# Token order on partitions, and the rounding and subtraction of transposed probabilities for two query blocks at a time

### What is the reference?

```python
probs = softmax(h_flat @ router_w, axis=-1)          # 4096 tokens, 8 experts
gates, idx = top_k(probs, 2)
gates = gates / gates.sum(-1, keepdims=True)
...                                                  # experts; y: their outputs, gated and summed
x = x + y
...
x = _ln(x) * (1.0 + scale) + shift
q = (x @ Wq + bq)...; k = (x @ Wk + bk)...; v = (x @ Wv + bv)...   # 8 batches, 16 heads of 16
scores = einsum('bhqd,bhkd->bhqk', q / sqrt(16), k) + attention_bias   # bias 8 x 16 x 512 x 512
scores = where(src_mask, -inf, scores)
probs = softmax(scores, axis=-1)
ctx = einsum('bhqk,bhkd->bhqd', probs, v)
x = x + (ctx @ Wo + bo)
```

### What does the change do?

Tokens p*4 + t of a batch now lie together on partition p in attention, in the mask and in the loads of the first feed-forward batch; the queries of the projections are written in that order of columns, and the bias of one head is loaded as four neighbouring rows for each partition. Slot rows and logit differences stay in SBUF instead of going through HBM, the gates of all batches are made at once, and a batch's gathers wait only for the merge that frees their buffer. The slots of a pair of batches are assigned right after its choice of experts. In attention, two PSUM tiles of two banks each take the place of four tiles of one bank; the rounding and the subtraction each run once for two units (the odd one calls them), rounding at lag 4 and subtraction at lag 5.

```diff
@@ -538,8 +534,8 @@
                     eng.dma_start(x_in[h][:], by_token(w["x"][ds(2 * i + h, 1)])).then_inc(x_loaded[h], 16)
 
                 def load_mask(i):
-                    eng.dma_start(mask_raw[:].bitcast(I32), w["mask_Bx1xSxS_bk0"][ds(2 * i, 2)]
-                                  .rearrange("b o (t p) s -> p (b o t) s", p=P)).then_inc(mask_loaded, 16)
+                    eng.dma_start(mask_raw[:].bitcast(I32).rearrange("p (b t) s -> p b (t s)", b=2), w["mask_Bx1xSxS_bk0"][ds(2 * i, 2)]
+                                  .rearrange("b o (p t) s -> p b (o t s)", p=P)).then_inc(mask_loaded, 16)
 
                 def store_y0(i, h):
                     eng.wait_ge(y0_ready, 2 * i + h + 1)
...
@@ -695,8 +680,6 @@
                 def body(i, next, after, before=True):
                     if next:
                         up(i + 1, 1)
-                    if before:
-                        count(i - 1)
                     if after:
                         for h in two:
                             turn_x(i + 2, h, free=(zT_sb, 2 * i + h + 1))
@@ -709,6 +692,7 @@
                         logits(i, h)
                     if after:
                         up(i + 2, 0)
+                    count(i)
                     if next:
                         for h in two:
                             turn_z(i + 1, h, free=(rows_sb, 2 * i + h + 1))
...
@@ -961,8 +950,7 @@
 
                 def assign(step, i):
 
-                    eng.wait_ge(gaps_stored, 16 * (i + 1))
-                    eng.tensor_tensor(gap[:], top[:, 1, :], top[:, 0, :], ALU.subtract)
+                    eng.tensor_tensor(k["gap"][:, ds(i, 1), :].rearrange("p o t -> p (o t)"), top[:, 1, :], top[:, 0, :], ALU.subtract)
                     eng.wait_ge(rank_ps, i + 1)
                     eng.sem_inc(passed_dve, 1)
                     ahead = route_bank[:, T2 * NE:2 * T2 * NE].rearrange("p (t e) -> p t e", e=NE)
...
@@ -982,21 +970,19 @@
                         if next:
                             add_residual(step, i + 1, h)
                         time_moments(step, i, h)
-                    if before:
-                        assign(step, i - 1)
                     for h in two:
                         style(step, i, h)
                     if next:
                         for h in two:
                             first_affine(step, i + 1, h)
                     choose(step, i)
+                    assign(step, i)
 
                 eng.memset(zeros[:], 0.0).then_inc(zeroed, 1)
                 for h in two:
                     eng.memset(hidT[h][A0:A0 + 1, :], 1.0)
                 eng.memset(chosen[:, T2, :], 0.0)
                 eng.tensor_copy(base[:], k["region"][:, 0, :]).then_inc(constants, 1)
...
@@ -1299,7 +1284,7 @@
 
 
 def head_bias(w, head):
-    return w["fside_Bx16xSxS_0"].rearrange("b h (t p) s -> (b h) p t s", p=P)[ds(head, 1)].rearrange("o p t s -> (o p) t s")
+    return w["fside_Bx16xSxS_0"].rearrange("b h (p t) s -> (b h) p t s", p=P)[ds(head, 1)].rearrange("o p t s -> (o p) t s")
 
 
 def stage_qkv(nc, w, k):
...
@@ -1427,28 +1404,28 @@
 
             @block.gpsimd
             def _(eng):
-                def gather(i, h, tiles):
-                    if tiles.start == 0:
-                        eng.wait_ge(slots_loaded[h], 16 * (i + 1))
-                        eng.sem_inc(passed_pool, 1)
+                def gather(b, tiles):
+
+                    if tiles.start == 0 and b >= 2:
+                        eng.wait_ge(summed, b - 1)
                     for t in tiles:
                         for j in two:
-                            eng.indirect_dma_start(e_row[h][j][:, t, :], None, k["e_rows"],
-                                                   bass.IndirectOffsetOnAxis(slots[h][:, 2 * t + j:2 * t + j + 1], 0)
-                                                   ).then_inc(e_gathered[h], 16)
+                            at = (b * TT + t) * 2 + j
+                            eng.indirect_dma_start(e_row[b % 2][j][:, t, :], None, k["e_rows"],
+                                                   bass.IndirectOffsetOnAxis(k["row_i"][:, at:at + 1], 0)
+                                                   ).then_inc(e_gathered[b % 2], 16)
 
                 def root(b):
                     eng.wait_ge(var_ready, b + 1)
                     eng.tensor_tensor(rstd[:], var[:], k["half"][:, 0:TT], ALU.pow).then_inc(rstd_ready, 1)
 
-                def body(b, i, h, next, after):
-
+                def body(b, h, next, after):
...
                         last.then_inc(xT_sb, 1)
 
-                def gate_odds(b, i, h):
-                    eng.wait_ge(x_loaded[h], 32 * (i + 1))
-                    eng.activation(odds[h][:], gap[h][:], ACT.Exp).then_inc(odds_ready, 1)
-
                 def body(b, i, h, next, after):
                     eng.wait_ge(qk_split, 4 * (b + 1))
                     eng.wait_ge(qk_stored[h], 16 * 8 * (i + 1))
                     for n in range(4):
                         eng.wait_ge(qk_ps, 4 * b + n + 1)
                         for dst in (qk, qk_hi[h]):
-                            last = eng.activation(dst[:, n, :], qk_bank[n][:], ACT.Identity, bias=bias[:, n:n + 1],
-                                                  scale=(HD ** -0.5 if n < DC else 1.0))
+                            if n < DC:
+                                last = eng.activation(dst[:, n, :].rearrange("c (t p) -> c p t", p=P),
+                                                      qk_bank[n][:].rearrange("c (p t) -> c p t", p=P),
+                                                      ACT.Identity, bias=bias[:, n:n + 1], scale=HD ** -0.5)
+                            else:
+                                last = eng.activation(dst[:, n, :], qk_bank[n][:], ACT.Identity, bias=bias[:, n:n + 1],
+                                                      scale=1.0)
                         last.then_inc(qk_sb, 1)
                     if next:
                         modulate(b + 1, 1 - h)
...
             @block.vector
             def _(eng):
-                steps = 5
+                steps = 3
 
                 def mix(b, i, h):
 
-                    step = Chain(eng, dve, 2 + steps * b)
-                    eng.wait_ge(odds_ready, b + 1)
-                    step(eng.tensor_scalar(gate[h][:, 0, :], odds[h][:], 1.0, None, ALU.add))
-                    step(eng.reciprocal(gate[h][:, 0, :], gate[h][:, 0, :]))
+                    step = Chain(eng, dve, 5 + steps * b)
+                    share = lambda j, t: gate[:, j, ds(b * TT + t, 1)]
+                    eng.wait_ge(x_loaded[h], 16 * (i + 1))
                     eng.wait_ge(e_gathered[h], 16 * 2 * TT * (i + 1))
+                    eng.sem_inc(passed_dve, 1)
                     for t in range(TT):
-                        eng.scalar_tensor_tensor(x[h][:, t, :], e_row[h][0][:, t, :], gate[h][:, 0, t:t + 1], x[h][:, t, :],
+                        last = eng.scalar_tensor_tensor(x[h][:, t, :], e_row[h][0][:, t, :], share(0, t), x[h][:, t, :],
                                                  ALU.mult, ALU.add)
-                    step(eng.tensor_tensor(gate[h][:, 1, :], gate[h][:, 0, :], odds[h][:], ALU.mult))
+                    step(last)
                     for t in range(TT):
-                        last = eng.scalar_tensor_tensor(x[h][:, t, :], e_row[h][1][:, t, :], gate[h][:, 1, t:t + 1],
+                        last = eng.scalar_tensor_tensor(x[h][:, t, :], e_row[h][1][:, t, :], share(1, t),
                                                         x[h][:, t, :], ALU.mult, ALU.add)
                     last.then_inc(summed, 1)
                     eng.wait_ge(summed, b + 1)
...
@@ -1670,7 +1650,7 @@
         inv_sum, both = ([m.sb(f"{name}{n}", shape) for n in range(2)] for name, shape in (("inv_sum", [P, TT]), ("both", [P, TT, HD])))
         heads_out = m.sb("heads_out", [P, TT, G * HD])
         score_bank = [m.ps(f"score_bank{n}") for n in range(2)]
-        pT_bank = [m.ps(f"pT_bank{n}") for n in range(4)]
...
@@ -1693,6 +1673,10 @@
                 turn(it, True, True)
             turn(TURNS, False, True)
 
+        def of_two(tile, t):
+
+            return tile[:, :, (t - 1) * P:(t + 1) * P].rearrange("p c (t q) -> p t c q", q=P)
+
         def before(it, s, lag, new, old):
 
             if s >= lag:
...
@@ -1720,7 +1704,7 @@
                                   ).then_inc(mask_loaded[half], 16)
 
                 def store(it):
-                    eng.dma_start(k["heads"][ds(it, 1)].rearrange("o (t p) n -> p (o t) n", p=P), heads_out[:]
+                    eng.dma_start(k["heads"][ds(it, 1)].rearrange("o (p t) n -> p (o t) n", p=P), heads_out[:]
                                   ).then_inc(stored, 16)
 
                 def turn(it, new, old, more=True):
...
@@ -1838,19 +1822,19 @@
                                start=True, stop=True).then_inc(scores_ps, 1)
 
                 def transposes(it, s, old):
-                    u = U * it + s
```

(31 more changed lines are left out.)

### What does the profiler show before the change?

The page is one execution under the profiler, slowest core; times in us unless marked ns, Lnnn a source line. Parts: engine busy times, 40 slices in busy tenths (PEclk is TensorE's granted clock), DMA queues, the critical chain, the costliest instruction groups (busy, mean ns, idle before and its releaser), DMA issues. The chain is left out here.

```text
span 1850.5 us, 38452 instructions
## 1 busy us (share of the span) xinstructions
PE 1595.5 (86%) x10427; PEld 1296.5 (70%) x10427; DVE 1446.1 (78%) x3335; ACT 1274.2 (69%) x2426; POOL 893.5 (48%) x652
## 2 busy tenths in 40 slices
PE   5754299999999993765399999999999999699998
PEld 3332299999999993655367777777777777478887
DVE  3785588888888883665399999999999999556665
ACT  2586266666666661444299999999999999454553
POOL 2357300000000003555389899988998899323443
PEclk9786699999999996777699999999999999899999
DMA  3545667666766753778699899988898888302210
GB/s 62 210 158 179 236 199 232 222 208 226 231 210 218 231 185 93 241 236 241 185 295 272 262 270 261 271 254 270 257 270 270 261 261 262 79 8 61 68 34 35
DMA packets 290434, 371.37 MB, mean 201 GB/s; under 512 B 66774, under 2 KB 176279, under 8 KB 289879
## 3 DMA queue, kind: packets, MB, share of 16 engines
q1 hardware_dynamic: 283990, 353.95, 63.2%
q0 software_dynamic: 6400, 16.92, 2.7%
HBM read 301.76 MB, written 69.03 MB: 200 GB/s over the span
## 5 line engine op out<-in xcount | busy, mean ns | idle before, releaser
L1892 ACT ACTIVATE att_probs<-att_negated,att_neg_max 128x512 f32<-128x512 f32 x512 | 373.1, 729 | 23.0 <-DVE att_neg_max L1939 23.0
L1948 DVE TENSOR_TENSOR att_pT_lo<-att_pT_bank,att_pT_hi 128x512 fp32r<-128x512 f32 x512 | 351.2, 686 | 0.4 <-ACT att_pT_hi L1900 0.3
L1436 POOL DMA_INDIRECT qkv_e_row<-scratch_e_rows,qkv_slots x64 | 63.7, 995 | 547.1 <-DMA qkv_slots<-scratch_slots 530.4
L1846 PE MATMUL att_pT_bank<-kept_ident,att_probs 128*128 128x128 f32 x2048 | 308.0, 273 | 0.0
L1900 ACT CAST att_pT_hi<-att_pT_bank 128x512 fp32r<-128x512 f32 x512 | 296.0, 578 | 5.8 <-PE att_pT_bank L1846 0.2
L1846 PEld LDWEIGHTS att_pT_bank<-kept_ident,att_probs 128*128 128x128 f32 x2048 | 256.4, 141 | 43.8 <-issue 0.9
L1837 PE MATMUL att_score_bank<-att_qk 128*128 128x512 f32 x512 | 241.8, 473 | 23.1 <-DMA att_qk<-scratch_qk_rows 20.9
L1858 PE MATMUL att_mix_bank<-att_pT_hi,att_v 128*33 128x512 f32 x512 | 222.3, 434 | 1.1 <-ACT att_mixed L1906 1.1
L1858 PE MATMUL att_mix_bank<-att_pT_lo,att_v 128*33 128x512 f32 x512 | 202.0, 395 | 0.0
L1217 PE MATMUL moe_down_bank<-moe_w_hi,moe_hid_hi 128*128 128x256 f32 x624 | 182.4, 292 | 12.9 <-DVE moe_hid_lo L1282 12.8
L1939 DVE CUSTOM_DVE_ANT_0 att_negated<-att_score_bank,attention_ahead_bias 128x512 f32<-128x512 f32 x256 | 175.2, 685 | 6.3 <-PE att_score_bank L1837 1.8
(11 more groups left out here) (352 smaller groups left out, 4136.1 us busy)
## 6 DMA issues: line engine op xcount, KB each, us to landing
attention_ahead_bias<-in_fside_Bx16xSxS_dram SPq DMA_DIRECT2D x64, 1024.0 KB, 6.1
att_bias<-in_fside_Bx16xSxS_dram SPq DMA_DIRECT2D x64, 1024.0 KB, 6.2
moe_w<-in_L_cond_exp_w_dram SPq DMA_DIRECT2D x58, 1024.0 KB, 7.2
att_qk<-scratch_qk_rows SPq DMA_DIRECT2D x384, 64.0 KB, 5.3
moe_ahead_w<-in_L_cond_exp_w_dram SPq DMA_DIRECT2D x20, 1024.0 KB, 5.4
scratch_e_rows<-moe_out SPq DMA_DIRECT2D x39, 256.0 KB, 2.0
scratch_v_rows<-qkv_v_parts SPq DMA_DIRECT2D x8, 1056.0 KB, 9.1
att_v<-scratch_v_rows SPq DMA_DIRECT2D x128, 66.0 KB, 4.9
```

The source lines that it names most:

```text
L1436: eng.indirect_dma_start(e_row[h][j][:, t, :], None, k["e_rows"], bass.IndirectOffsetOnAxis(slots[h][:, 2 * t + j:2 * t + j + 1], 0)).then ...
L1846: last = eng.transpose(pT_bank[s % 4][:, c * P:(c + 1) * P], probs[s % 4][:, c * P:(c + 1) * P], k["ident"][:])
L1892: eng.activation(probs[s % 4][:], negated[s % 4][:], ACT.Exp, bias=neg_max[s % 4][:], scale=-1.0).then_inc(probs_ready, 1)
L1948: eng.tensor_tensor(pT_lo[j % 2][:, :, cols], pT_bank[s % 4][:].rearrange("p (c q) -> p c q", q=P), pT_hi[j][:, :, cols].bitcast(F32), ALU ...
```

### What were the times without the change?

| | us |
|---|---|
| median of 3 runs | 1854.62 (1853.95 to 1857.43) |
| the profiled execution's own time | 1852.22 |
| its span in the profile | 1850.5 |

### What did the forecast say?

VectorE was taken to bound attention before; after the change, a closed loop in which VectorE and ScalarE wait for each other. 1854.6 + 280 (attention) - 20 (stage before it) = 2115 us, range 2040 to 2180.

### What happened to the run time?

The kernel now needs 12.2% more time.

| | before | after |
|---|---|---|
| median, us | 1854.28 (1852.62 to 1857.43, 4 runs) | 2082.34 (2080.37 to 2083.85, 4 runs) |
| ratio | 1 | 1.1222, 95% interval 1.1202 to 1.1241 |
| span of the profiled execution, us | 1850.5 | 2082.0 |
| from the start to the first weight load for a transpose of probabilities | 925.8 | 911.7 |
| from there to the last such load: attention | 663.6 | 905.8 |

The kernel became 12% slower. Attention took 242.2 us more, 7.08 us a head in place of 5.18 (the stage over 128); the stages ahead of it took 14.1 us less, the stretch behind it 3.4 us more; -14.1 + 242.2 + 3.4 = 231.5, the difference of the spans. The 3.4 us belong to attention too: from the last load for a transpose to the issue of the last store of its result 13.3 us pass in place of 9.1.

A forecast was written before the change was run, and what follows sets the result against it.

The forecast's parts named there:

- VectorE bounds attention before, without a gap: Attention, kernel before: VectorE issues without a gap and sets the pace, 5.20 us from one head's reciprocal to the next.
- The loop takes 3.56 us for two blocks: Attention: maximum, exponential, rounding, subtraction and next maximum close a loop, 0.74 + 0.63 + about 1.0 + 0.04 + about 1.15 us.
- The reciprocal adds 0.25 us a head: Attention: the reciprocal adds about 0.25 us to two loops, making 7.4 us a head against 5.20.
- the forecast +280 of attention: Attention: 128 heads, each 2.2 us longer, add 280 us.
- 20 us come off ahead of attention: Stage before attention: gathers start sooner; of VectorE's 27.2 us wait for gathered rows, with other small loads gone, 20 us saved.
- The price of the work goes down but can't enter the loop: Attention: instructions get cheaper, yet 280 us are added; wider bias transfers or less PE work cannot enter the loop.
- The sum: Whole kernel: 1854.6 + 280 - 20 = 2115 us; chance of slower 0.92.

### Why the kernel got slower, and where the prediction was off

**Main cause.** The paired subtraction was moved to five steps behind its second block's scores. Each engine takes its program in order (maximum and exponential two steps behind the scores, rounding four, subtraction five), and by these orders VectorE may not make the maximum of block u+4 before it has subtracted the pair ending at u; that subtraction needs ScalarE's rounding, which stands behind the exponential of block u+2, which needs the maximum of u+2. The steps (maximum, exponential, rounding, subtraction, next maximum) became a closed loop of 3.52 us for two blocks, seen link by link in the trace after, where two blocks had cost 5.18 / 2 = 2.59 us. Attention went from 663.6 to 905.8 us, more than all of the loss. Two runs show that the lag makes the loop: with the subtraction alone put back to lag six attention fell to 722.6 us (the kernel to 1903.06 us, ratio to before 1.0241, 1.0217 to 1.0264); and the kernel before, with its narrow subtraction moved from lag six to four, closed the same loop once for every block and took 2523.65 us in its one run, where durations read from the old trace had given 2545.

The Trainium skill, on the page "Trainium Architecture — The Big Picture", section "Inside one NeuronCore", says that each engine runs its own stream of instructions and meets the others only at semaphores; the trace after agrees, since VectorE waited 276.0 us for ScalarE and ScalarE 280.4 us for VectorE while an exponential took 727 ns against 729 before.

Point by point:

- *VectorE bounds attention before, without a gap.* Right but for 0.1 us a head. VectorE was busy 393.87 of 400 us between 1100 and 1500 us before and 278.82 after; since ScalarE was busy 396.59 and TensorE 400.00 of the same 400 us before, these shares alone do not single VectorE out. Its starts do: between 1200 and 1400 us a subtraction came 0.61 us after each maximum and a maximum 0.60 us after a subtraction, and with the reciprocal between them 0.95 us, which makes 4 x 0.61 + 3 x 0.60 + 0.95 = 5.19 us a head, against a measured pace of 5.18. In the 0.95 us a gap is left: the reciprocal started 0.70 us after the subtraction, 0.03 us behind the end of ScalarE's copy of the rows. So the chain that cost VectorE 83.6 us once the paired subtraction was put back to lag six was already tight.
- *The loop takes 3.56 us for two blocks.* Right: 3.52 us in a stretch of the trace after. Each term came out within 0.02 us: maximum to exponential 0.72 (forecast 0.74), to the rounding 0.63 (0.63), the rounding 0.99 (about 1.0), from its end to the subtraction 0.04 (0.04), the subtraction to the next maximum 1.14 (about 1.15).
- *The reciprocal adds 0.25 us a head.* Too large: after the change a maximum started 1.22 us behind a subtraction with a reciprocal between them and 1.14 us without, so it adds 0.08. In the old kernel that maximum came 0.25 us after a reciprocal that had just waited for the copied rows; in the new one it came 0.08 us after a reciprocal whose rows had been there for 1.01 us. The other runs sort the same way, in medians between 1200 and 1400 us: 0.25 us where the reciprocal waits (subtraction put back to lag six; pairs undone), 0.08 to 0.09 us where it does not (rounding ahead of the exponential; narrow subtraction at lag four; reciprocal one step later). Over 128 heads this is (0.25 - 0.08) x 128 = 22 us of the 38 by which the forecast +280 of attention exceeded the measured +242; the rest is the rounding up of 7.37 to 7.4 and terms of hundredths of a microsecond.
- *20 us come off ahead of attention because gathers start sooner and VectorE no longer waits 27.2 us for gathered rows.* The size was too large, and the wait that was named did not go away: VectorE still waited 25.3 us for gathered rows after the change. Everything ahead of attention got 14.1 us shorter in this pair of traces. With the pairs undone and the rest of the change kept the kernel took 1839.04 us, ratio 0.9896 (0.9873 to 0.9918). Most of the gain lies where the batches merge the gathered rows: from the first merge to the last 151.1 us passed before, and 134.6 to 135.8 us in all five kernels with the new gathers. One wait that did shrink there is VectorE's for the root of the variance, which GpSimd makes: 15.0 us before and 3.6 after. Which of the edits ahead of attention gives the 1% was not taken apart.
- *The price of the work goes down but can't enter the loop.* Right: two narrow subtractions of 686 ns became one of 1224 ns, two roundings of 578 ns one of 994 ns, and the kernel was 228 us slower.
- *The sum.* The forecast of 2115 us lies 33 us above the measured 2082.34: attention was forecast 38 us too long, and part of that was hidden because the gain elsewhere was taken too large.

For the width of those operations the Trainium skill, on the page "Vector Engine (DVE) Microarchitecture Reference", section 5.2, gives 1.0417 ns for a column and about 75 ns for an instruction on VectorE, and 0.833 ns for a column on ScalarE. The traces agree on the columns: (1224 - 686) / 512 = 1.05 ns and (994 - 578) / 512 = 0.81 ns. They agree on VectorE's 75 ns as well, if starts are taken: a maximum started 0.60 us after a subtraction of 512 columns and 1.14 us after one of 1024, about 0.07 us above the columns in both.

**What opening the loop did not give back.** Even without the loop the pairs did not pay. With the subtraction at lag six and the reciprocal of the row sums one step later attention took 708.6 us against 663.0 with one block at a time, and the wait moved from the reciprocal (83.6 us, for the copied rows) to the maximum (89.1 us, for scores). Putting the rounding ahead of the exponential, with lag five kept, gave 1962.75 us: transposes then waited 136.4 us for exponentials and roundings 146.0 us for transposes. Here, work in pieces twice as long left several waits between three engines where one block at a time had left almost none; that VectorE's own work, about 5.0 us a head, would set the pace as soon as the first loop was cut was wrong in all three tries. What sets the remaining 46 us stays open.

### What carries over to other kernels?

Before engines' work is merged into longer pieces, or a stage is moved closer to the one that feeds it, write down each engine's order and look for a closed chain that passes from engine to engine; the sum of its links by durations of the old trace estimates the time of one turn, whatever the busy times say (here 3.56 against 3.52 us measured). A lag between producer and consumer is worth its buffers when it keeps such a chain open: one step was worth 183 us here. And where three engines are each busy for nearly all of a stage, saving the fixed part of an instruction can cost more in waits than it saves.

### What did the runs show of the hardware?

The link between VectorE and ScalarE was short: in the changed kernel between 1200 and 1400 us it took 0.03 to 0.04 us from the end of a rounding to the start of the subtraction that waited for it, and as long from the end of a maximum to the start of the exponential, 56 times each. With the narrow subtraction at lag four the first of the two was 0.03 us in the median and 0.12 us at most.

A reciprocal of 4 columns, 0.17 to 0.18 us by itself, delayed the maximum behind it by 0.08 us when its input had long been there and by 0.25 us when it had just waited for it.

The granted TensorE clock was 1.00, the level of 2.4 GHz, from 912 to 1817 us in the changed kernel; in the kernel before it was 0.98 from 926 to 1100 us and 1.00 from there to 1580 us. So none of attention's loss is a matter of the clock.

The stretch ahead of attention is less steady than the whole: in five kernels with the same program there it ended at 909.9, 911.7, 915.6, 916.6 and 921.4 us, and in two with the old program at 925.8 and 931.2 us, so a gain of some microseconds in it can't be read from one profile.
